# Value bias and extra value row: from a bias table on TensorE to shifted values and a biased context

## The diff under test

The value bias less the extra value row is made into a row per pair (`DV`), broadcast over the partitions. GpSimd adds it to the values in place after ScalarE has stored them, and the context matmuls wait for that (`v_shift`) instead of for the store. ScalarE adds the extra value row to the context as a bias per partition while it rounds (`CHI`), and VectorE does the same for the low half (`CLO`). `bo` is added to `X` by GpSimd in four slots of a layer. The table, its matmuls, transposes and copies are gone. The rows come by one broadcast load with each set of weights, and one for `bo` at the start. The diff, without declarations:

```diff
             e.dma_start(W[a][:, :, :, :], wall[m].rearrange("j (c p) n -> p j c n", p=P)).then_inc(w_in[a], 16)
+            e.dma_start(VROW[a][:, :, :].rearrange("p j n -> p (j n)"), vrow[m].partition_broadcast(P)
+                        ).then_inc(w_in[a], 16)
...
         load(1, 1)
+        e.dma_start(BO[:, :, :].rearrange("p l d -> p (l d)"), borow.partition_broadcast(P)).then_inc(bo_in, 16)
...
                 e.wait_ge(w_split, m + a - 1)
-                e.wait_ge(bw_done, m + a - 1)
...
                         pattern=[[-1, P]], channel_multiplier=1).then_inc(ident_done, 1)
-        e.memset(EA[:, :, :], 0.0)
-        e.memset(EB[:, :, :], 0.0).then_inc(e_made, 1)
-        e.memset(PTB[:, :, :], 1.0)
-        e.memset(PRT[:, :, :], 0.0).then_inc(zeros_set, 1)
+        e.memset(PRT[:, :, :], 0.0).then_inc(prt_zero, 1)
...
                                     WHI[a][:, j, :, :].bitcast(F32), ALU.subtract)
-            e.tensor_tensor(E2[a][:, :, :], EA[:, bass.ds(2 * m, 2), :], EB[:, bass.ds(2 * m, 2), :],
-                            ALU.subtract)
+            e.wait_ge(w_in[a], 16 * (m - a) + 32)
+            e.tensor_tensor(DV[a][:, :], VROW[a][:, 0, :], VROW[a][:, 1, :], ALU.subtract)
...
-        e.wait_ge(e_made, 3)
+        def slot(L, n, at, pair, hp, last):
+            g, a = at % G, (at // G) % 2
+            front, norm_now = pair is not None, turning(L, at, last)
+            if front:
+                for j in range(2):
+                    e.wait_ge(v_out, 2 * n + j + 1)
+                    vs = V[at % 2][:, 2 * j:2 * j + 2, :]
+                    e.tensor_tensor(vs, vs, DV[a][:, :].unsqueeze(1).to_broadcast([P, 2, 2 * K]),
+                                    ALU.add).then_inc(v_shift, 1)
+                if g == 1:
+                    split(pair + 1, 1 - a)
+            if norm_now is not None:
+                norm_lo(e, norm, *norm_now)
+            if at == 0:
+                e.tensor_copy(BOL[:, :].unsqueeze(1), BO[:, bass.ds(L, 1), :]).then_inc(bo_set, 1)
+            if last and 1 <= at <= G:
+                e.wait_ge(bo_set, L + 1)
+                e.wait_ge(x_settled, 2 * n + 2)
+                xs = X[:, (at - 1) * GT:at * GT, :]
+                e.tensor_tensor(xs, xs, BOL[:, :].unsqueeze(1).to_broadcast([P, GT, D]),
+                                ALU.add).then_inc(bo_added, 1)
...
             norm_lo(e, norm, 0, g)
+        e.wait_ge(bo_in, 16)
         with e.Fori(0, NL) as L:
-            norm_lo(e, norm, L, G - 1)
-            split(L * HP + 1, 1)
-            with e.Fori(0, HP // 2 - 1) as i:
-                for a in range(2):
-                    split(L * HP + i * 2 + 2 + a, a)
-            split(L * HP + HP, 0)
-            for g in range(G - 1):
-                norm_lo(e, norm, L + 1, g)
+            slots(e, L, slot)
...
                         e.wait_ge(norm.scaled, (L + 1) * G * DC)
-                    if j == 1 and last and at > LASTP + 1:
-                        e.wait_ge(ptb_out, L * G + at - LASTP - 1)
-                        e.wait_ge(bw_out, L + 1)
...
                 values(0)
-            if bridge:
-                e.wait_ge(p_ready, n)
-                if front:
-                    e.wait_ge(k_out, 2 * n + 2)
-                else:
-                    e.wait_ge(norm.scaled, ((L + 1) * G + G - 2) * DC)
-                gb = at - LASTP - 1
-                for p in range(GT):
-                    i = e.transpose(PROJ[2][0:32, p * P:(p + 1) * P], PTB[:, gb * GT + p, :], ident[:, :])
-                i.then_inc(ptb_turned, 1)
-                if gb == 0:
-                    e.wait_ge(bwt_sum, (L + 1) * BWTN)
-                    for c in range(DC):
-                        i = e.transpose(PROJ[3][0:32, c * P:(c + 1) * P], BWT[:, c, :], ident[:, :])
-                    i.then_inc(bw_turned, 1)
...
-                e.wait_ge(v_out, 2 * n)
+                e.wait_ge(v_shift, 2 * n)
...
                     e.wait_ge(sub_done, n)
-                if g == 0:
-                    for c in range(DC):
-                        for h in range(2):
-                            i = e.matmul(logits[:, 1, 448 + 32 * c:480 + 32 * c],
-                                         W[a][:, 3, h, c * P:(c + 1) * P], E2[a][:, h, :],
-                                         start=(h == 0), stop=(h == 1))
-                    i.then_inc(bw_done, 1)
...
-                e.wait_ge(ptb_out, L * G + at - LASTP)
...
                 e.wait_ge(c_lo, 2 * n)
-                if bridge:
-                    e.wait_ge(bw_out, L + 1)
-                    e.wait_ge(ptb_out, L * G + at - LASTP)
...
                         dst = bank[3 + j][:, p * 256:(p + 1) * 256]
-                        if bridge:
-                            e.matmul(dst, PTT[:, (at - LASTP - 1) % 2, ts], BW[:, :], start=True, stop=False)
...
                             i = three(e, dst, CHI[:, h, ts], CLO[:, h, ts], WHI[ab][:, 3, h, :],
-                                      WLO[ab][:, 3, h, :], h == 0 and not bridge, h == 1)
+                                      WLO[ab][:, 3, h, :], h == 0, h == 1)
...
+                e.wait_ge(norm.scaled, ((L + 1) * G + G - 2) * DC)
...
         def slot(L, n, at, pair, hp, last):
-            a = (at // G) % 2
+            a, ab = (at // G) % 2, ((at - 1) // G) % 2
...
                 values_out(0)
-            if bridge:
-                e.wait_ge(ptb_turned, L * G + at - LASTP)
-                e.activation(PTT[:, (at - LASTP - 1) % 2, :], PROJ[2][0:32, :], ACT.Copy).then_inc(ptb_out, 1)
...
                     e.wait_ge(c_done, 2 * n - 1 + h)
-                    e.activation(CHI[:, h, :], bank[3 + h][:, :], ACT.Copy).then_inc(c_hi, 1)
+                    e.activation(CHI[:, h, :], bank[3 + h][:, :], ACT.Identity,
+                                 bias=PB[ab][:, 4, h:h + 1]).then_inc(c_hi, 1)
...
         def slot(L, n, at, pair, hp, last):
-            g, a, gb = at % G, (at // G) % 2, (at - 1) % G
+            g, a, gb, ab = at % G, (at // G) % 2, (at - 1) % G, ((at - 1) // G) % 2
...
                 e.wait_ge(ri_done, n)
-                e.tensor_tensor(PTB[:, gb * GT:(gb + 1) * GT, bass.ds(2 * hp, 2)].rearrange("p t h -> p h t"),
-                                ex[:, :, S].rearrange("p (h t) -> p h t", h=2),
-                                ri[:, :].rearrange("p (h t) -> p h t", h=2), ALU.mult)
...
             if bridge and gb == 0:
-                e.wait_ge(bw_turned, L + 1)
-                e.tensor_copy(BW[:, :], PROJ[3][0:32, 0:D]).then_inc(bw_out, 1)
...
                     e.wait_ge(c_hi, 2 * n - 1 + h)
-                    e.tensor_tensor(CLO[:, h, :], bank[3 + h][:, :], CHI[:, h, :].bitcast(F32),
-                                    ALU.subtract).then_inc(c_lo, 1)
+                    e.scalar_tensor_tensor(CLO[:, h, :], bank[3 + h][:, :], PB[ab][:, 4, h:h + 1],
+                                           CHI[:, h, :].bitcast(F32), ALU.add, ALU.subtract
+                                           ).then_inc(c_lo, 1)
...
                 e.wait_ge(s_done, n + 1)
-                if g == 0:
-                    e.wait_ge(bwt_sum, (BWTN - HP) * L + 2 + pair)
-                    e.tensor_tensor(BWT[:, :, :], BWT[:, :, :],
-                                    logits[:, 1, 448:512].rearrange("p (c n) -> p c n", n=32),
-                                    ALU.add).then_inc(bwt_sum, 1)
...
             if back:
+                if last and at > G:
+                    e.wait_ge(bo_added, L * G + at - G)
...
         def round_set(m, a):
-            e.wait_ge(w_in[a], 8 * (m - a) + 16)
+            e.wait_ge(w_in[a], 16 * (m - a) + 32)
...
-        e.wait_ge(zeros_set, 1)
-        e.wait_ge(e_made, 1)
-        for t, j in ((EA, 4), (EB, 3)):
-            flat = t[:, :, :].rearrange("p m n -> p (m n)")
-            for L in range(NL):
-                e.tensor_copy(flat[:, L * H * 32:L * H * 32 + (H - 1) * 33 + 1:33],
-                              PH[:, j, L * H:(L + 1) * H])
-        e.tensor_scalar(EB[:, 0:NL * H, H], PH[:, 3, 0:NL * H], -1.0, None, ALU.mult).then_inc(e_made, 2)
+        e.wait_ge(prt_zero, 1)
...
         with e.Fori(0, NL) as L:
-            e.memset(BWT[:, :, :], 0.0).then_inc(bwt_sum, 1)
-            e.wait_ge(bwt_sum, L * BWTN + 1)
-            e.tensor_copy(BWT[:, :, H + 1], PM[:, bass.ds(L * LNP + 4, 2)]).then_inc(bwt_sum, 1)
...
-e.wait_ge(w_in[1], 8 * SETS)
+e.wait_ge(w_in[1], 16 * SETS)
...
              ).reshape(NL * HP, 4, 256, 256), *sets("L0_xattn_w_fc1", "L0_xattn_w_fc2")]),
+        "vrow": np.concatenate([np.stack([given(f"L0_xattn_{n}{i}").reshape(HP, 2 * K) for n in ("bv", "bias_v")], axis=1)
+                    .reshape(HP, 4 * K) for i in (1, 2)] + [np.zeros((2, 4 * K), np.float32)]),
+        "borow": np.concatenate(both("bo")),
```

(16 more changed lines are left out.)

## What the kernel has to compute

```python
def _cross_attention(q_in, kv_in, wq, bq, wk, bk, wv, bv, wo, bo, bias_k, bias_v):
    qh = (q_in @ wq + bq).reshape(b, q_len, H, K)
    kh = (kv_in @ wk + bk).reshape(b, t, H, K)
    vh = (kv_in @ wv + bv).reshape(b, t, H, K)
    kh = concatenate([kh, broadcast_to(bias_k, (b, 1, H, K))], axis=1)
    vh = concatenate([vh, broadcast_to(bias_v, (b, 1, H, K))], axis=1)
    logits = einsum('bqhk,bthk->bhqt', qh, kh) / sqrt(K)
    weights = softmax(logits, axis=-1)
    ctx = einsum('bhqt,bthk->bqhk', weights, vh).reshape(b, q_len, H * K)
    return ctx @ wo + bo

x = x + _cross_attention(layer_norm(x), ctx_2048, ...)   # layer 1, then again with layer 2
```

## Where the time went without the edit

| what | before |
|---|---|
| median of 3 runs | 1512.36 us (1511.91 to 1512.64) |
| span of the profiled execution | 1511.0 us |
| PE busy | 1426.2 us (94%) |
| PEld busy | 1274.8 us (84%) |
| DVE busy | 895.5 us (59%) |
| ACT busy | 626.1 us (41%) |
| POOL busy | 340.7 us (23%) |

### Profiler output for the unedited kernel

How to read it: one execution, slowest core, us unless ns; L and a number is a source line. 1 busy time by engine, 2 the same in 40 slices (tenths; PEclk the granted TensorE clock), 3 DMA queues, 4 the chain that set the end, 5 groups by cost and what they waited for, 6 DMA issues and landing times. The chain is left out here.

```text
span 1511.0 us, 29462 instructions
## 1 busy us (share of the span) xinstructions
PE 1426.2 (94%) x11575; PEld 1274.8 (84%) x11575; DVE 895.5 (59%) x1929; ACT 626.1 (41%) x1053; POOL 340.7 (23%) x322
## 2 busy tenths in 40 slices
PE   4999999999999899999999999998898999997898
PEld 3899899899998778988998999986787888887787
DVE  6566567566666646666665666665523377776422
ACT  4533344334333543433343344343422336666521
POOL 4201101101011111101101011020754035555654
PEclk8999999999999979999999999997899999999899
DMA  5000000000000000000000000000000000001000
GB/s 169 29 29 1 30 5 25 30 1 29 29 2 29 1 30 1 29 29 1 29 1 30 29 1 29 29 1 1 25 0 8 0 1 1 0 0 60 4 28 28
DMA packets 28991, 30.42 MB, mean 20 GB/s; under 512 B 651, under 2 KB 28883, under 8 KB 28883
## 3 DMA queue, kind: packets, MB, share of 16 engines
q1 hardware_dynamic: 28658, 28.72, 6.0%
q10 hardware_dynamic: 226, 0.10, 0.0%
HBM read 26.72 MB, written 2.10 MB: 19 GB/s over the span
## 5 line engine op out<-in xcount | busy, mean ns | idle before, releaser
L296 POOL TENSOR_TENSOR WLO<-W,WHI 128x512 fp32r<-128x512 f32 x68 | 85.1, 1283 | 793.5 <-DVE WHI L623 793.5
L168 PE MATMUL bank<-SRC_HI,WHI 128*128 128x512 f32 (+1 forms) x576 | 233.4, 405 | 18.5 <-issue 14.6
L169 PE MATMUL bank<-SRC_LO,WHI 128*128 128x512 f32 (+1 forms) x576 | 231.9, 403 | 0.0
L170 PE MATMUL bank<-SRC_HI,WLO 128*128 128x512 f32 (+1 forms) x576 | 231.5, 402 | 0.0
L570 DVE STREAM_TRANSPOSE PRT<-PR 32x256 f32<-32x256 f32 x512 | 223.3, 436 | 8.4
L591 DVE TENSOR_TENSOR CLO<-bank,CHI 128x512 fp32r<-128x512 f32 x128 | 88.2, 691 | 159.3 <-ACT CHI L502 159.1
L478 ACT ACTIVATE QT<-bank,PB 128x512 f32<-128x512 f32 x128 | 88.2, 690 | 209.2 <-PE bank L170 209.2
L168 PE MATMUL bank<-WHI,CHI 128*128 128x256 f32 x512 | 155.2, 303 | 0.0
L168 PE MATMUL bank<-WHI,SRC_HI 128*128 128x256 f32 x512 | 149.4, 292 | 0.0
L168 PEld LDWEIGHTS bank<-SRC_HI,WHI 128*128 128x128 f32 x576 | 111.2, 193 | 42.7 <-issue 15.4
L170 PE MATMUL bank<-WHI,CLO 128*128 128x256 f32 x512 | 145.6, 284 | 0.0
(11 more groups left out here) (182 smaller groups left out, 2976.5 us busy)
## 6 DMA issues: line engine op xcount, KB each, us to landing
W<-in_wall SPq DMA_DIRECT2D x18, 1024.0 KB, 5.6
V<-in_ctx SPq DMA_DIRECT2D x4, 512.0 KB, 5.5
X<-in_x SPq DMA_DIRECT2D x4, 512.0 KB, 6.5
mlp_w<-in_w SPq DMA_DIRECT2D x2, 1024.0 KB, 7.4
out<-X SPq DMA_DIRECT2D x4, 512.0 KB, 3.0
W<-in_qw SPq DMA_DIRECT2D x1, 256.0 KB, 3.9
W<-in_kw SPq DMA_DIRECT2D x1, 256.0 KB, 4.1
W<-in_vw SPq DMA_DIRECT2D x1, 256.0 KB, 4.9
```

Of the source, the lines that this page charges most:

```text
L168: e.matmul(dst, a_hi, b_hi, start=start, stop=False, **kw)
L169: e.matmul(dst, a_hi, b_lo, start=False, stop=False, **kw)
L170: return e.matmul(dst, a_lo, b_hi, start=False, stop=stop, **kw)
L296: i = e.tensor_tensor(WLO[a][:, j, :, :], W[a][:, j, :, :], WHI[a][:, j, :, :].bitcast(F32), ALU.subtract)
```

## Measured

The edit saved 2.6% of the run time.

The changed kernel takes 1473.32 us (median of 4 runs, 1470.97 to 1477.87), beside 1512.46 us for the kernel before: a ratio of 0.9743, 95% interval 0.9722 to 0.9764. That is 39.1 us less.

What follows compares the result with a forecast made beforehand. The prediction took TensorE to bound the attention layers, busy 94% of the span. Its terms, 15 + 24.6 + 2 - 1.5 - 1 = 39 us off 1512.4, gave 1473 us, range 1463 to 1485 us.

Steps and rivals of the forecast that it cites:

- The table's products: In the eight slots that end a layer, removing the four products with the bias table saves 3.07 us each, 24.6 us.
- The bias products: Between the second values and the logits, removing the 16 groups of bias products on TensorE saves 15 us.
- The table's transposes: Busy 4.8 us on TensorE; only 2 us counted as saved, since VectorE's normalization is as late in most of those slots.
- stay hidden: 128 added GpSimd additions, about 1283 ns each, cost no time, because shifted values are wanted about 10 us later.
- strongest danger: Additions late for context matmuls or holding back VectorE: 1.28 us in 64 slots, 82 us, about 1555 us; slower, chance 0.04.
- The roundings with a bias: Context rounding on ScalarE may cost 0.1 us more per half: hidden in ordinary slots, some 1.5 us in eight last slots.
- The row loads at the start: Loading the added rows may cost 1 us at the start of the kernel.

## Review

### Why the prediction was right

The main cause is that TensorE, the bound of the attention layers, lost matmuls, most of all the four products with the bias table in each of the eight slots that end a layer: put back alone on zeros, they raised the time from 1473.3 to 1499.1 us, 25.8 of the 39.1 us won. The forecast of 1473 us, against 1473.32 us measured, names this cause rightly. That it came so close is luck, since a gain and a loss that it left out, 11.4 and 10.2 us by the lengths of the slots, nearly cancel. A slot's length is taken here from the start of its context matmuls to the start of the next slot's.

- **The table's products, forecast at 24.6 us: right.** In the profile a pair of their records is busy 0.69 us, but the stretch was read from its start to the start of the next work, 6.02 us with them and 2.95 us without. After the change it measured 2.93 us, and 6.01 us with the products put back. Most of the gain is there because every one of these matmuls stood in line with others on the engine that sets the pace.
- **The bias products, forecast at 15 us: a little too high.** They were read as busy time, 15.6 us in 16 groups. By the lengths of the slots a group costs 0.82 us, 13 us in all, since the records of neighbouring matmuls overlap. Put back alone on zeros they raised the time by 8.2 us only. In that kernel's profile none of the four stretches behind the loop's jumps ran at the lower clock, against two of four in the changed kernel's, and the part behind the attention layers was 4.0 us shorter; what set either was not isolated.
- **The table's transposes, forecast at 2 us: small, as forecast.** Six stretches at the ends of the layers, which hold six of the eight slots, lost 18.9 us, and 17.7 us returned with the products alone; 1.2 us are left for transposes, copies and waits. That is a net figure: GpSimd's additions cost 0.85 us in the same stretches, so about 2 us are an estimate of the whole.
- **The additions on GpSimd "stay hidden": this step failed.** Only the moment at which the shifted values are wanted was examined, and for that they were early enough; the eight additions of bo, of 2.4 us each, were given no price. But GpSimd's additions stand ahead of its weight subtractions: they pushed these, which used to run mostly while VectorE was idle or worked on PSUM, over VectorE's next copy and probabilities, which work in SBUF. In one of these slots the copy took 1.04 us in place of 0.17 us, and under an addition of bo the probabilities took 2.13 us in place of 0.69 us. VectorE's slack ahead of the context matmuls was smaller than that. Without the additions the attention's slots, those with a jump left aside, were 10.2 us shorter and the kernel took 1457.4 us; where the other 6 us came from was not shown. With only the order turned round, subtractions first, 44 of 46 ordinary slots were back at 14.34 to 14.47 us and the kernel took 1469.2 us. With the additions of bo alone left out it took 1467.1 us. The forecast named sharing of memory with VectorE as its strongest danger, but priced it at 82 us for all slots; it struck 0.3 us after each split and 0.7 us after each addition of bo. The Trainium skill, "SBUF — State Buffer", section "Who interferes with whom", says that a VectorE instruction with two SBUF inputs contends with a GpSimd instruction that reads SBUF, that the ports they share are an exclusive lock, and that the order of issue decides who blocks. The trace agrees: the probabilities, with two SBUF inputs, start 0.81 us after an addition of bo, take 2.13 us and end 0.55 us behind its end, while the reductions, and the sums with one input from PSUM, keep their 0.69 us beside GpSimd. The copy has one input and is held too; no run here separates why.
- **The weight loads were overlooked: the missing gain.** The old bias products read the raw weights, so the next load into that buffer had to wait for them, and twice in each layer the load of 1 MB ran while the slot loop jumped back. TensorE then waited 3.6 to 3.7 us for instructions. Afterwards the 24 query and key matmuls took 7.24 to 8.19 us, part of them at 1.2 GHz, where they take 5.72 us at the full 2.4 GHz. Without that wait the load comes earlier, TensorE waits 1.7 to 2.0 us, and two of four stretches keep the full clock: the four slots with a jump lost 14.7 us, of which the bias products explain 3.3 us (four times 0.82), so about 11.4 us are the load's: 7.3 us of shorter waits and 4.0 us of clock. The clock's part is no fixed sum, since with the load early it fell behind five of 24 jumps, in some profiles behind none. With the load alone put back at its late place, now with 256 KB of rows besides its 1024 KB, the time rose by 14.2 us to 1487.5 us. The Trainium skill, "Runtime: NRT & Kernel Launch", section "Instruction fetch mechanics", says that a taken branch whose target is not at hand must fetch it by DMA before execution goes on. The trace agrees: at every jump the last packet of the DMA queue named instruction before TensorE goes on, 16 KB, starts 2.6 to 3.2 us ahead of that. Beside the load it starts 0.75 to 1.62 us after TensorE's last matmul, as the load runs out, and otherwise 0.6 to 1.2 us before that matmul ends; its own 0.9 to 1.4 us do not grow. What holds its start back while the load runs, no run here shows.
- **The roundings with a bias.** ScalarE's went from 597 to 688 ns and VectorE's from 691 to 750 ns a half. In ordinary slots they are hidden, as forecast: without GpSimd's additions the slots were 14.34 to 14.39 us, as long as before the change, with the longer roundings in place. What they cost at the ends of the layers, forecast at 1.5 us, was not isolated.
- **The row loads at the start, forecast at 1 us.** The first context matmul came 1.8 us later, and 1.1 to 3.1 us later in six edited versions of the changed kernel; that the loads are the cause was not tested.

### What to carry to other kernels

Work that is removed from an engine also removes its waits: ask which transfers were held back by it, and what they will now run beside or get clear of, above all the jumps of a loop. Work that is moved to an idle engine is hidden only if what already runs on that engine keeps its place too: look up what the pushed-back instructions will overlap, and whether two engines then read the same memory. A total that comes out right is no proof of its terms; lengths of slots, taken from start to start, told them apart where the medians could not.

### What the runs showed of the hardware

- A copy of 16 columns by VectorE, 0.17 us alone, took 1.02 to 1.05 us in 18 of its 64 places in the changed kernel, where GpSimd worked in SBUF beside it: how much is moved says nothing of how long it can be held.
- A load of 1024 KB that began 2.8 to 2.9 us before TensorE's last matmul ended made TensorE's wait for instructions at a loop's jump 3.6 to 3.7 us long, and 4.2 to 4.4 us with 256 KB of rows behind it; without a load the wait was 1.5 to 2.1 us. The 16 KB packet of instructions was not slower beside the load, it started later. All eight stretches behind the long waits had matmuls at the lower clock; behind the 24 short ones five had.
- Four matmuls of 32 rows by 256 columns in plain float32 among rounded ones cost 3.1 us in a slot (6.01 us less 2.93 us), far more than the 0.28 us that a record of a rounded one of 128 rows and 256 columns lasts would suggest.
- The runs of the changed kernel spread by 6.9 us (1470.97 to 1477.87), though most of its slots agree with those of the variants within 0.05 us. The profiles differ at the jumps and behind the last context matmul (461.4 to 465.5 us in the changed kernel and five edited versions of it, 469.0 us in the one with the table's products, which has some of them there); the cause of the spread of 4 us was not sought.
